# A sequential attention scan with an expert-gated attention layer: the order inside the scan step, one copy moved to ScalarE, extra matmuls on TensorE

### Which function is being tuned?

```python
def _L0_attn_ref(feature, wq_w, wq_b, w2_w, w2_b, ln_g, ln_b):     # feature [8, 512, 128], W = 64
    q_local = feature @ wq_w + wq_b
    def step(buf, q_i):                                            # buf: the last 64 values
        ki = jnp.concatenate([buf, jnp.zeros((B, 1, D))], axis=1)
        scores = jnp.einsum('bwd,d->bw', q_i[:, None, :] * ki, w2_w) + w2_b[0]
        alpha = softmax(scores, axis=1)
        v_i = jnp.einsum('bwd,bw->bd', ki, alpha)
        return jnp.concatenate([buf[:, 1:, :], v_i[:, None, :]], axis=1), v_i
    _, vs = jax.lax.scan(step, feature[:, :W, :], qs)              # 448 steps, each needs the one before
    v_local = jnp.concatenate([feature[:, :W, :], vs], axis=1)     # (in the order of tokens)
    return _layer_norm(jnp.tanh(v_local) * feature + feature, ln_g, ln_b)

def _L0_ffn_ref(src, ...):                                         # 16 heads of 64, 8 experts, top 2, FF = 512
    q, k = rope(src @ Wq), rope(src @ Wk)
    gv, go = gate(src, Wsel_v), gate(src, Wsel_o)                  # sigmoid, kept where it is in the top 2
    v = einsum('bsd,bhse,hedp->bhsp', src, gv, Wv)
    o = softmax(q k^T / 8) @ v
    src = layer_norm(src + einsum('bsp.., go, Wo'))
    return layer_norm(src + relu(src @ W1 + b1) @ W2 + b2)

x = x + _L0_attn_ref(layernorm(x), ...)
x = x + _L0_ffn_ref(layernorm(x), ...)
```

### What was edited?

In a step, the score product is issued ahead of the reciprocal, and what follows waits for the reciprocal. The copy of a tile's values into `vT` moves from GpSimd to ScalarE, straight from PSUM, ahead of the copy to `base_T`. In the last tile of the scan TensorE projects the first pair's queries and keys of two token tiles into bank 5; VectorE rotates them right after the scan, and after the scan only the third and the fourth token tile are projected. `keep_clock(n)` issues n matmuls of 128x256 into bank 2, which nothing reads, at four places after the scan. In the feed-forward layer `source_low(0)` comes before `weighted`. Two early buffers change their places in memory.

```diff
--- before.py
+++ after.py
@@ -81,6 +81,7 @@
 X2_STATS, X2_MOMENTS, X2_TRANSPOSE, XT_COPY = (1, 4), (1, 5), (1, 11), (1, 13)
 LOGITS, GATE_EXP, GATE_LOG, GATE_SIGMOID = (2, 2), (2, 5), (2, 7), (2, 9)
 LARGEST_AT = ((2, 11), (2, 15), (3, 3), (3, 8))
+FIRST_PAIR_AT = (8, 10)
 
 UNITS_FROM, VALUES_TO = 3, TILES_OF_TOKENS
 
@@ -178,10 +179,10 @@
         neg_w2 = early("neg_w2", [P, 1])
         neg_bias = early("neg_bias", [P, 1])
         neg_w2b = early("neg_w2b", [P, 1])
+        wraw = early("wraw", [P, 2, 512])
+        v_units = early("v_units", [P, 2 * PAIR_SLOTS, E * PD])
         attn_rows = early("attn_rows", [P, 2, D])
         attn_g, attn_b = attn_rows[:, 0, :], attn_rows[:, 1, :]
-        wraw = early("wraw", [P, 2, 512])
-        v_units = early("v_units", [P, 2 * PAIR_SLOTS, E * PD])
         largest = early("largest", [P, G])
         known_stats = early("known_stats", [P, STATS])
         known_moments = early("known_moments", [P, 2])
@@ -579,11 +580,6 @@
             mean_products(FIRST)
             nc.gpsimd.memset(kh[:].bitcast(F32), 0.0).then_inc(s["kh_cleared"], 1)
             for m in range(FIRST, TILES):
-                k = m - FIRST
-                if k:
-
-                    pool.wait_ge(s["v_moved"], k + 1)
-                    copy(vT[:, (m - 1) * TILE:m * TILE], base_T[:, m % 2, slot(m - 1)]).then_inc(s["v_stored"], 1)
                 if m == TILES_OF_TOKENS:
                     pool.wait_ge(s["loaded_late"], 16 * len(LATE))
                 if m + 1 < TILES:
@@ -700,6 +696,8 @@
             def values_by_feature(m):
 
                 act.wait_ge(s["vT_mm"], m - FIRST + 1)
+                if m + 1 < TILES:
+                    nc.scalar.copy(vT[:, m * TILE:(m + 1) * TILE], bank[6][:, 0:TILE]).then_inc(s["v_stored"], 1)
                 to = base_T[:, (m + 1) % 2, slot(m)] if m + 1 < TILES else vT[:, m * TILE:]
                 nc.scalar.copy(to, bank[6][:, 0:TILE]).then_inc(s["v_moved"], 1)
 
@@ -981,13 +979,13 @@
                 b = n % 2
                 dve.wait_ge(s["e_ready"], n + 1)
                 rz, raw_n = rz_row[:, n % 4:n % 4 + 1], raw[:, n % 4:n % 4 + 1]
-                normaliser = own.count(nc.vector.reciprocal(rz, z_row[b]))
                 e = by_slot(e_row[b])
+                if n + 1 < STEPS:
+                    own.count(nc.vector.tensor_tensor_reduce(
+                        by_slot(terms[:, 0, :]), row(m, u + 1), e, 1.0, 0.0, ALU.mult, ALU.add, score[b]))
+                scored = own.count(nc.vector.reciprocal(rz, z_row[b]))
                 if u == 0:
                     dve.wait_ge(s["c_reset"], m - FIRST + 1)
-                if n + 1 < STEPS:
-                    product = own.count(nc.vector.tensor_tensor_reduce(
-                        by_slot(terms[:, 0, :]), row(m, u + 1), e, 1.0, 0.0, ALU.mult, ALU.add, score[b]))
                 if n:
 
                     dve.wait_ge(s["c_kept"], n)
@@ -995,11 +993,11 @@
                                                ALU.mult, ALU.add, raw_n).then_inc(s["c_ready"], 1)
                 if n + 1 < STEPS:
 
-                    own.written(product)
+                    own.written(scored)
                     nc.vector.scalar_tensor_tensor(key_block(m)[:, u, u + 1:u + 2], score[b], rz,
                                                    shift[:, 1 - b:2 - b], ALU.mult, ALU.max).then_inc(s["max_ready"], 1)
                 else:
-                    own.written(normaliser)
+                    own.written(scored)
                 if n + 2 < STEPS:
                     if n:
 
@@ -1068,21 +1066,10 @@
                         known_largest(t, LARGEST_AT.index((j, u)))
 
 
-            dve.wait_ge(s["loaded_late"], 16 * len(LATE))
-            done(nc.vector.tensor_tensor(x1n[:, KNOWN, :], xs[:, KNOWN, :], attn_b, ALU.add))
-            dve.wait_ge(s["last_exp"], 3)
-            e_last = gated[:, KNOWN, :]
-            done(nc.vector.tensor_tensor(e_last, e_last, fs[:, KNOWN, :], ALU.mult))
-            moments(gated[:], LAST, EPS / 4)
-
-            dve.wait_ge(s["known_values"], KNOWN * H // 2)
-            weighted(gated, attn_g, LAST)
-            done(scaled(LN_ATTN, lambda t: x1n[:, t, :], x1n, LAST))
-
             def rotate(b, hp, part):
 
                 dve.wait_ge(s["qk_mm"], b * (PAIRS * 2) + hp * 2 + part + 1)
-                x = bank[6][:].rearrange("p (t a r) -> p t a r", t=2, a=4)
+                x = bank[5 if (hp, part) == (0, 0) else 6][:].rearrange("p (t a r) -> p t a r", t=2, a=4)
                 o = qk_sb[:, 2 * part:2 * part + 2, :, :]
                 hr = NROT // 2
                 if part == 0:
@@ -1098,6 +1085,19 @@
                 done(nc.vector.tensor_tensor(rot2[:, :, :, hr:], x[:, :, :, 0:hr], table(sin_t, hr, NROT), ALU.mult))
                 nc.vector.tensor_copy(o[:, :, :, NROT:], x[:, :, :, NROT:]).then_inc(s["qk_read"], 1)
                 nc.vector.tensor_tensor(o[:, :, :, 0:NROT], o[:, :, :, 0:NROT], rot2[:], ALU.add).then_inc(s["qk_ready"], 1)
+
+            dve.wait_ge(s["loaded_late"], 16 * len(LATE))
+            done(nc.vector.tensor_tensor(x1n[:, KNOWN, :], xs[:, KNOWN, :], attn_b, ALU.add))
+            dve.wait_ge(s["col_ready"], STEPS)
+            rotate(0, 0, 0)
+            dve.wait_ge(s["last_exp"], 3)
+            e_last = gated[:, KNOWN, :]
+            done(nc.vector.tensor_tensor(e_last, e_last, fs[:, KNOWN, :], ALU.mult))
+            moments(gated[:], LAST, EPS / 4)
+
+            dve.wait_ge(s["known_values"], KNOWN * H // 2)
+            weighted(gated, attn_g, LAST)
+            done(scaled(LN_ATTN, lambda t: x1n[:, t, :], x1n, LAST))
 
             def value(h):
 
@@ -1223,9 +1223,9 @@
                 for i, part in enumerate(TILE_HALVES):
                     dve.wait_ge(s["z_transposed"], i + 1)
                     moments(z[i], part)
-                    weighted(z[i], ln1_g, part)
                     if i:
                         source_low(0)
+                    weighted(z[i], ln1_g, part)
                     scaled(LN_SRC + i, lambda t: ln1_b, src, part).then_inc(s["src_ready"], 1)
                 source_low(1)
 
@@ -1243,7 +1243,6 @@
 
             moments(x1n[:], LAST)
             centred(x1n[:], LN_X1, x2n[:], LAST).then_inc(s["x2_ready"], 1)
-            rotate(0, 0, 0)
             dve.wait_ge(s["xhi_ready"], 1)
             nc.vector.tensor_tensor(XTlo[:, LAST_TOKENS], XTn[:, LAST_TOKENS], XThi[:, LAST_TOKENS].bitcast(F32),
                                     ALU.subtract).then_inc(s["xlo_ready"], 1)
@@ -1430,6 +1429,22 @@
                         if n >= before:
                             pe.wait_ge(s["known_unit"], 2 * H * t + n - before + 1)
                         experts_values(t, n, bank[bank_])
+
+            def project(dst, hp, t):
+
+                for x, w in PARTS:
+                    last = nc.tensor.matmul(dst, xhl[x][:, t * P:(t + 1) * P], whl[w][:, bass.ds(hp * 256 + WQK, 256)],
+                                            start=(x, w) == PARTS[0], stop=(x, w) == PARTS[-1])
+                return last
+
+            def first_queries_keys(t):
+
+                if t == 0:
+                    pe.wait_ge(s["known_xt_split"], KNOWN)
+                    pe.wait_ge(s["w_split"], NW)
+                last = project(bank[5][:, t * 256:(t + 1) * 256], 0, t)
+                if t:
+                    last.then_inc(s["qk_mm"], 1)
 
             all_loaded(pe)
             pe.wait_ge(s["f_ready"], 1)
@@ -1490,12 +1505,21 @@
                     if u in between:
                         between[u]()
                     ahead(m, u)
+                    if m + 1 == TILES and u in FIRST_PAIR_AT:
+                        if u == FIRST_PAIR_AT[0]:
+                            half_taken(m, MEANS_BANK_HALF)
+                        first_queries_keys(FIRST_PAIR_AT.index(u))
 
 
             pe.wait_ge(s["v_stored"], TILES - FIRST - 1)
             pe.wait_ge(s["v_moved"], TILES - FIRST + 1)
             pe.wait_ge(s["col_ready"], STEPS)
             nc.tensor.transpose(bank[0][:, 0:P], vT[:, LAST_TOKENS], ident[:]).then_inc(s["v_transposed"], 1)
+
+            def keep_clock(count):
+
+                for _ in range(count):
+                    nc.tensor.matmul(bank[2][:, 0:256], whi[:, 0:P], whi[:, 0:256], start=True, stop=True)
 
             def values(h):
 
@@ -1511,18 +1535,9 @@
 
             def queries_keys(b, hp, part):
 
-                n = b * PAIRS + hp
-                if n:
-
-                    pe.wait_ge(s["vm_ready"], 2 * n + part + 1)
-                elif part:
-                    pe.wait_ge(s["qk_read"], 1)
+                pe.wait_ge(s["vm_ready"], 2 * (b * PAIRS + hp) + part + 1)
                 for i in range(2):
-                    t = 2 * part + i
-                    for x, w in PARTS:
-                        last = nc.tensor.matmul(bank[6][:, i * 256:(i + 1) * 256], xhl[x][:, t * P:(t + 1) * P],
-                                                whl[w][:, bass.ds(hp * 256 + WQK, 256)],
```

(12 more changed lines are left out.)

### What did one profiled run look like?

How to read it: one execution, slowest core, us unless ns; L and a number is a source line. 1 busy time by engine, 2 the same in 40 slices (tenths; PEclk the granted TensorE clock), 3 DMA queues, 4 the chain that set the end, 5 groups by cost and what they waited for, 6 DMA issues and landing times.

```text
span 744.4 us, 17608 instructions; the slowest of 8 cores (743.2 to 744.4 us)
## 1 busy us (share of the span) xinstructions
PE 593.9 (80%) x3947; PEld 471.8 (63%) x3947; DVE 671.1 (90%) x5456; ACT 507.3 (68%) x2167; POOL 316.7 (43%) x616
## 2 busy tenths in 40 slices
PE   4465557799875678998566988759999999999985
PEld 2343334566653456666344666537899999998985
DVE  2899999999989999999899999968888888888865
ACT  2788777677767767777666777744675775675742
POOL 1444453757653355675424576426124224225001
PEclk9999999999999999999999999998999999999997
DMA  4122218000000000000000000000000000000000
GB/s 104 41 62 71 59 29 242 2 2 1 2 2 2 1 2 2 2 2 2 1 1 2 1 2 2 1 0 1 1 2 1 1 1 2 1 2 1 2 1 15
DMA packets 5815, 12.49 MB, mean 17 GB/s; under 512 B 976, under 2 KB 2640, under 8 KB 5584
## 3 DMA queue, kind: packets, MB, share of 16 engines
q1 hardware_dynamic: 5712, 11.37, 5.8%
HBM read 11.10 MB, written 0.26 MB: 15 GB/s over the span
## 4 chain that ended last, share of the span: by engine, by line
DVE 60%; PE 34%; issue 3%; POOL 1%; ACT 1%; DMA 0%; POOLq 0%; DVEq 0%; ACTq 0%
DVE terms L1007 10%; PE bank L1276 9%; DVE k_scores L999 9%; DVE rz_row L984 8%; PE bank L1563 7%; DVE coeffs L1012 7%; DVE terms L970 7%; DVE terms L989 6%; PE bank L1590 6%; DVE terms L994 5%; DVE bank L989 4%; PE bank L1603 2%; PE bank L1604 2%; PE bank L1523 2%; PE bank L1508 2%
## 5 line engine op out<-in xcount | busy, mean ns | idle before, releaser
L1369 PE MATMUL bank<-base_scores,raw 32*32 32x31 f32 (+15 forms) x896 | 132.0, 231 | 101.3 <-DVE raw L994 89.9
L710 ACT ACTIVATE bank<-k_scores,shift 32x32 f32<-32x32 f32 x448 | 140.0, 313 | 83.7 <-DVE k_scores L999 64.7
L1369 PEld LDWEIGHTS bank<-base_scores,raw 32*32 32x32 f32 x896 | 79.1, 135 | 176.1 <-DVE raw L994 157.6
L717 ACT ACTIVATE k_scores<-bank,rz_row 32x31 f32<-32x31 f32 (+1 forms) x448 | 116.8, 261 | 23.8 <-PE bank L1369 18.5
L1007 DVE CUSTOM_DVE_ANT_0 terms<-k_scores,bank,rz_row 32x32 f32<-32x32 f32 x446 | 111.2, 249 | 0.6 <-ACT k_scores L717 0.3
L994 DVE CUSTOM_DVE_ANT_0 terms<-coeffs,bank 32x32 f32<-32x32 f32 x448 | 95.2, 212 | 0.0
L999 DVE SCALAR_TENSOR_TENSOR k_scores<-bank,rz_row,shift 32x1 f32<-32x1 f32 x447 | 92.1, 206 | 0.0
L1012 DVE TENSOR_SCALAR coeffs<-raw,rz_row 32x1 f32<-32x1 f32 x448 | 88.3, 197 | 0.1
L970 DVE CUSTOM_DVE_ANT_0 terms<-k_scores,bank 32x32 f32<-32x32 f32 x447 | 84.6, 189 | 0.0
L989 DVE CUSTOM_DVE_ANT_0 terms<-k_scores,bank 32x32 f32<-32x32 f32 x447 | 80.2, 179 | 0.0
L444 POOL TENSOR_TENSOR vm<-vm 128x256 f32<-128x256 f32 (+1 forms) x32 | 19.1, 597 | 130.9 <-DVE vm L1108 129.5
(11 more groups left out here) (251 smaller groups left out, 1743.6 us busy)
## 6 DMA issues: line engine op xcount, KB each, us to landing
wraw<-in_wsplit SPq DMA_DIRECT2D x21, 256.0 KB, 3.0
wo<-in_wo SPq DMA_DIRECT2D x1, 4096.0 KB, 17.1
rows<-in_rows SPq DMA_DIRECT2D x1, 320.0 KB, 5.3
xs<-in_x SPq DMA_DIRECT2D x1, 256.0 KB, 3.4
w<-in_w SPq DMA_DIRECT2D x1, 256.0 KB, 5.9
out<-probs SPq DMA_DIRECT2D x2, 128.0 KB, 1.8
attn_rows<-in_attn_rows SPq DMA_DIRECT2D x1, 128.0 KB, 4.1
wsel<-in_wsel SPq DMA_DIRECT2D x1, 128.0 KB, 4.1
```

The source lines that it names most:

```text
L710: nc.scalar.activation(by_slot(e_row[n % 2]), row(m, u), ACT.Exp, bias=shift[:, n % 2:n % 2 + 1], scale=-1.0, accum_out=z_row[n % 2]).then ...
L717: nc.scalar.activation(key_block(m)[:, u, after(u):], column_bank[:, 0:ROWS - after(u)], ACT.Identity, scale=rz_row[:, n % 4:n % 4 + 1]).t ...
L1369: nc.tensor.matmul(column_bank[:, 0:ROWS - after(u)], raw[:, n % 4:n % 4 + 1].to_broadcast([KEYS, KEYS]), base_scores[:, m % 2, after(u):R ...
```

### How fast was the old version?

| what | before |
|---|---|
| time, median of 3 | 746.75 us (746.66 to 748.01) |
| profiled execution | 746.25 us, span of its slowest core 744.4 us |
| spans of the 8 cores | 743.2 to 744.4 us, granted clock 0.988 to 0.989 |
| busy: TensorE, VectorE, ScalarE, GpSimd | 593.9, 671.1, 507.3, 316.7 us |
| steps of the scan | first score product at 21.1 us, last at 483.6 us |

### What was predicted before the run?

The scan was taken to bound the kernel, in it one chain of VectorE and ScalarE. The terms summed as 19 - 1 + 1 + 3 = 22 us, from 746.75 to 724.7 us, range 717 to 736.

### Did it help?

The edit saved 1.6% of the run time.

The changed kernel takes 735.24 us (734.63 to 735.39), the kernel before 746.73 us (746.66 to 748.01) beside it. The ratio is 0.9841, 95% interval 0.9824 to 0.9858. The profiled execution took 735.13 us, with a span of 733.3 us on its slowest core, core 2, the same core as before.

What follows compares the result with a forecast made beforehand.

Steps and rivals of the forecast that it cites:

- The order saves 0.05 us in each of 447 steps, 22 us, of which 19 stay.: Scan step: with the product ahead of the reciprocal, the maximum starts at about 0.31 instead of 0.37 us; 19 us gained.
- The VectorE queue has room for a step of 0.94 us.: Scan step: VectorE's queue still has room when the step shrinks from 1.00 to 0.94 to 0.95 us.
- The store costs 1 us.: Scan, per tile: ScalarE's copy into vT delays the copy to base_T some 0.14 us, 27 times; 1 of 3.9 us charged.
- The rotation, the smaller projection and the fillers bring 4 us behind the scan.: Behind the scan: rotation and smaller projection about 1 us; fillers about 2 us from 730 to 737, first pair about 1.

### Why was the prediction right in direction and range, and wrong in its sum?

The kernel went from 746.73 to 735.24 us. The main cause is that ScalarE, and not GpSimd, stores the values by feature: with that change alone, put into the kernel before, the kernel took 739.04 us beside 747.31 us, 8.3 us less. On GpSimd the store stood in the queue behind sums and gates of the experts: in the longest case the values were ready at 218.98 us and stored at 221.66 us. TensorE's next scores against the older values needed the store, and VectorE needed their minimum; five times in the scan VectorE's chain of steps stood still for it, three times 1.1 us and twice 2.0 us, 7.2 us in all. With ScalarE storing straight from PSUM none of these five waits was left, the five tiles in which they had been were 8.25 us shorter together, and the other 23 tiles were as long as before within 0.02 us. The Trainium skill (Trainium Kernel Development and Optimization, Key Constraints) says that GpSimd cannot access PSUM; no run here shows that, but it fits the rows of before, in which GpSimd's store reads `base_T` and not the bank.

**"The order saves 0.05 us in each of 447 steps, 22 us, of which 19 stay."** The prediction put the score product ahead of the reciprocal and took the step for 0.05 us shorter. This is the step that failed. With the new order alone the kernel took 745.17 us beside 747.31 us: 2.1 us, and 2.7 us of scan on one core, 0.006 us a step. The reasoning on who releases the maximum was right before (the product's sum is out at 0.33 us behind the head of the step, the maximum starts at 0.37), but the reciprocal was mis-sized in its new place. I took its start as 0.11 us behind the product and its duration as 0.16, and put the maximum at 0.31. Behind a product that opens the step it starts 0.14 us later and takes 0.187 us (mean of 448, 0.154 before). With 0.03 us to the waiting instruction that is 0.36 us. The product's sum came late too, 0.27 us behind the head and not 0.24, but still ahead of the reciprocal's end at 0.33. A kernel in which the raw sum came behind the maximum, so that nothing stood between it and the reciprocal, kept those 0.36 us, so it is the reciprocal that holds the maximum and not the queue. The same three instructions changed their mean durations with their places: the reciprocal from 0.154 to 0.187 us, the product from 0.179 to 0.198, the raw sum behind them from 0.212 to 0.156. So a duration read in one place was no measure for another. The Trainium skill (VectorE: DVE Perf Modes, The DRAIN you can't avoid) says that a read of what VectorE has just written is not safe by itself, and that a semaphore, or one instruction between the two, makes it so. The wait for the reciprocal is such a semaphore; in the changed kernel the raw sum also stands between the two, and no run here leaves the wait out.

**"The VectorE queue has room for a step of 0.94 us."** No run speaks against it. In the changed kernel's step the queue is free again 0.94 us behind the head, 0.06 us ahead of the next one, and that with 0.05 us of waiting for the reciprocal in it. It was the exact place of the instructions that mattered: with the raw sum moved out of that wait, to behind the maximum, all that followed came 0.10 us later, the step became 1.04 us and the kernel took 758.07 us.

**"The store costs 1 us."** It brought 8.3 us. I priced only what the copy adds on ScalarE and did not ask what it takes away from GpSimd's queue and who waits behind that. The line that says it stood in the table of waits of the kernel before. Even the price finds no support: the two copies start 0.05 us apart, 1.4 us over 27 tiles if it were all on the chain, and the tiles without a wait got no longer by more than 0.02 us each.

**"The rotation, the smaller projection and the fillers bring 4 us behind the scan."** All that is behind the scan brought about 0.5 us by the medians: both scan changes together, without the rest, took 735.97 us beside 746.96 us, 11.0 us less, and the whole change 11.5 us less. Two parts nearly cancel. The feed-forward layer got 2.4 us faster, as forecast (2 us): its matmuls start 0.12 us apart in place of 0.21, at a granted clock of 1.00 in place of 0.64, and without its 30 fillers the kernel took 736.63 us. But the 12 fillers behind the scan, which I expected to gain 1 us, cost: they ran at the slow pace, 2.84 us in all, in front of a transposition whose input was ready 0.30 us after they began. It started 2.3 us later than in the kernel without them, which took 734.31 us beside 747.31 us. Moving the projection and the rotation into the scan and its wait gained nothing that can be seen: from the last score product to the first scores it is 17.4 us before and 17.6 us in the changed kernel without those fillers. With less projection left there the transposition did start a little earlier, 9.0 us behind the last score product and not 9.2, but TensorE went on at the slow pace: the eight transpositions of queries and keys took 1.97 us in place of 1.09.

So the range held, at 735.24 us with an upper end of 736, by luck: 17 us too much for the order (19 against 2.1) and 3.5 us too much behind the scan (4 against 0.5) were made up in part by 9 us too little for the store (a cost of 1 against a gain of 8.3). Had the store brought nothing, the time would by these numbers have been about 744 us, outside the range. Nearly three quarters of what was gained came from a change that was booked as a cost.

### What carries over to other kernels?

When a small copy moves from one engine to another, look first at the queue that it leaves: if it stood behind long work there, whoever waits for it gains, and the table of waits names the pair with its time. In a chain of short VectorE instructions, swapping two of them need not gain what their separate durations promise, since here the durations changed with the place (0.154 to 0.187 us for the reciprocal), and the swap brought 0.006 us a step where 0.05 was forecast. An instruction that fills another's wait can cost a good deal elsewhere: the raw sum, moved out of the wait, took 0.10 us more of VectorE's queue in each step. Filler matmuls have to fit into the wait at the pace at which TensorE runs when they start: 20 of them took 2.63 us ahead of the hidden layer, where TensorE was at the fast pace, and 12 took 2.84 us behind the scan, where it was not.

### What did the runs show of the hardware that was not expected?

The granted clock of the records can be wrong for a long stretch. In the profiled run of the changed kernel core 5 shows 0.50 from 250 to 320 us and core 2 shows 1.00, and both have the same busy time of TensorE, within 0.2% (windows, core 5 and then core 2):

```profile
250.00:320.00 70.00, 60.01 (x347) 43.22 (x346) 69.95 (x766) 54.11 (x287) 40.83 (x78) 0.50 0.01 2
```

```profile
250.00:320.00 70.00, 60.10 (x345) 43.24 (x345) 69.94 (x766) 54.16 (x288) 40.59 (x78) 1.00 0.01 2
```

On both cores the 128x256 matmuls of the expert values start 0.21 us apart in the scan, as the hidden layer's do at the slow pace, and not 0.12 us as at the fast one. Core 5's record, 0.50, which is 1.2 GHz, is the one that agrees with the matmuls; the records of the kernel before, with a mean of 0.988 to 0.989 on every core, overstate the clock of the scan, in which the same matmuls were 0.21 us apart on every core (at 299 us). In another run (both scan changes, nothing else) it is core 2 that shows 0.50 there, and its span, 733.0 us, is no longer than the others'. The start-to-start distance of equal matmuls in a row was the safer reading here. The Trainium skill (TensorE: Matmul & The Clock Gate, Wait — 56ns, not 53.3ns?) gives the number of columns over 1.2 GHz as that distance on a cold array, by estimate 0.213 us for 256 columns, and over 2.4 GHz plus 2.5 ns on a warm one, by estimate 0.109 us; the traces agree with the first, and have 0.12 us for the second. The same page of the Trainium skill (Seeing it yourself) warns that the clock events of a trace have been seen to be unreliable, and these two cores show a case of it.
